# Ten table look-ups by matmul over three batch tiles, and a new order of PE, ACT and DVE work in a one-core DLRM tower

## The chip, the cores and the metric

The kernel runs on one core of one Trainium2 chip. The time is device microseconds of one launch; lower is better. TensorE is called PE here, VectorE DVE, ScalarE ACT, GpSimd POOL, SyncE SP.

## What is computed

```python
# ids: (512, 26); tbl_f: (1000 to 125000 rows, 32); 26 fields, 32 embedding columns
e = stack([tbl_f[ids[:, f]] for f in range(26)], axis=1)            # (512, 26, 32)
layer = lambda x, x0, W, b: einsum('bik,bjk,hij->bhk', x, x0, W) + b # 128 outputs
x1 = layer(e, e, W1, b1)                                            # W1 (128, 26, 26)
x2 = layer(x1, e, W2, b2)                                           # W2 (128, 128, 26)
z = concatenate([x1, x2], axis=1).sum(-1)                           # (512, 256)
h = relu(concatenate([z, dense_ctx], 1) @ W_top1 + b_top1)          # 272 -> 512
h = relu(h @ W_top2 + b_top2)                                       # 512 -> 256
y = h @ W_top3                                                      # (512, 1)
```

## The kernel before

The batch is four tiles of 128 ids. Because z is a sum over the embedding columns, the kernel first forms, for each id, the sums over the 32 columns of all products of three embeddings ("triples"), and multiplies them by weights folded from W1 and W2.

**Start, once.** SP issues its transfers in a fixed order (L272 to L282): ids, W1, W2 in three pieces, `late_ids` broadcast to 125 partitions, seven whole tables of 1000 rows, the two top weights. PE multiplies W2 by W1 field by field (L623); ACT copies each result out of PSUM (L803 to L816). DVE adds the symmetric parts (`hand_over`, L447). When such a part is complete it counts the semaphore `added` up. PE then transposes the folded weights (`transpose_group`, L631) and the results are copied into `fold`: the early upper ones and the LOW ones by ACT (L867, L887), the last upper (HIGH) ones by DVE (L566).

**Rows of the embeddings.** POOL gathers one field of one tile with each indirect DMA (L306), 97 of them in order of tile and field. The seven fields in `LOOKED_UP` of the last tile are not gathered: DVE makes a one-hot of id/8 (`make_one_hot`), PE multiplies it by the table (L645), ACT copies the eight candidate rows out (L873), and DVE masks and sums them (`look_up`, L485 to L498) between tile 1 and tile 2.

**Per tile, DVE.** `multiply_low(n)`: transpose fields 0 to 13 (L402), products of pairs into `pairs` (L372), block-diagonal copy into `diag` (L265). `multiply_high(n)`: `place_fields` for the parts 14 to 21, 22 to 24 and 25, each of which waits for its gathers; after the last of them it counts `diag_ready`; then the upper pairs. Each product is preceded by a tiny memset (L365).

**Per tile, PE.** `make_triples(n, LOW)` and `make_triples(n, HIGH)`: eight runs each of four matmuls (L680) into four PSUM banks in turn; ACT copies each run into `triples` (`copy_triples`, L824). `make_z` (L692, L697, L702), then `layer1` (L721), `layer2` (L737), `layer3` (L747), with ACT between them (`copy_z`, `hidden1` L849, `hidden2` L855, `copy_y`). PE and ACT run the loop body z, layer 1, layer 2, layer 3 of tile n, then all triples of tile n+1, three times, and a last z and tower behind it. For tile 0 the second half of the HIGH triples stands behind the transposes of the HIGH weights (L755 to L761).

Of the kernel before, what the change touches and what calls it, by code (L numbers as in the profile page):

```python
# [5 lines left out]
BATCH = 512  # L6
# [88 lines left out]
LOOKED_UP = [4, 6, 10, 11, 15, 17, 22]  # L95
# [15 lines left out]
def build(nc, ids, late_ids, tables, vecs, dense, w1, w2, wt1, wt2, out):  # L111
# [5 lines left out]
    with ctx:  # L117
# [52 lines left out]
        step_of = sb("step_of", [P, looked], int32)  # L170
# [4 lines left out]
        IDX_AT, BELOW_ROW_AT, HOT_AT, TABLE_AT = (i * looked * P for i in range(4))  # L175
        late_idx = start_up[:, IDX_AT:IDX_AT + looked * P].bitcast(int32)
        not_below = start_up[:, BELOW_ROW_AT:BELOW_ROW_AT + looked * P]
        one_hot = start_up[:, HOT_AT:HOT_AT + looked * P]
        table_sb = start_up[:, TABLE_AT:TABLE_AT + looked * WIDE].rearrange("p (f w) -> p f w", w=WIDE)
# [53 lines left out]
        step_made, masked_made, looked_up = sem("step_made"), sem("masked_made"), sem("looked_up")  # L233
# [7 lines left out]
        WARM_UP = 16  # L241
        W1S_BANK, W1Q_BANK = range(2)
# [3 lines left out]
        BY_DVE = 3  # L246
# [64 lines left out]
        def _(dve):  # L311

            nc.vector.memset(w1q[:], 0.0).then_inc(cleared, 1)
            nc.vector.memset(w1s[:, W1_AT[HIGH]:W1_AT[HIGH] + N_HIGH], 0.0)

# [27 lines left out]

            nc.vector.memset(diag[:], 0.0).then_inc(cleared, 1)
            dve.wait_ge(cleared, 2)
            for g in range(GROUPS):
                nc.vector.memset(diag[EMB * g:EMB * (g + 1), :, g, ONE:THIRD], 1.0)
            nc.vector.memset(emb_t[:, :, ONE:THIRD], 1.0)
            nc.vector.memset(pairs[:, :, ONE_ONE:ONE_ONE + 1], 1.0)
            nc.vector.memset(pairs[:, :, SUMMED[LOW]:SUMMED[LOW] + 1], 1.0)  # L350

            for cols in (slice(0, SPLIT - BASE), slice(MID_STOP - BASE, FIELDS - BASE)):
                nc.vector.memset(fold_t[LOW][:, cols, SUMMED[LOW]:ROWS[LOW]], 0.0)

            nc.vector.memset(fold_t[HIGH][:, BASE:FIELDS, SUMMED[HIGH]:ROWS[HIGH]], 0.0)

            nc.vector.memset(fold_t[HIGH][:, :, 0:N_HIGH], 0.0)
            nc.vector.memset(stacked[:], 0.0).then_inc(zeroed, 1)
# [36 lines left out]
            def place_fields(n, part, and_diag=True):  # L395

                first, stop = PARTS[part]
                by_matmul = sum(first <= f < stop for f in LOOKED_UP) if n == TILES - 1 else 0
# [82 lines left out]
            def look_up():  # L481

                dve.wait_ge(found_made, FOUND_BANKS)
                dve.wait_ge(step_made, 1)
                nc.vector.tensor_tensor(step_mask[:], step_of[:].unsqueeze(2).broadcast_to([P, looked, STEPS]),  # L485
                                        step_no[:].unsqueeze(1).broadcast_to([P, looked, STEPS]),
                                        ALU.is_equal).then_inc(step_made, 1)
                dve.wait_ge(step_made, 2)
                for i in range(looked):
# [4 lines left out]
                for i, f in enumerate(LOOKED_UP):  # L494
                    dve.wait_ge(masked_made, i + 1)
                    last = nc.vector.tensor_reduce(emb[:, TILES - 1, f * EMB:(f + 1) * EMB],
                                                   found[:, i, :].rearrange("p (h k) -> p k h", k=EMB),
                                                   mybir.AxisListType.X, ALU.add)  # L498
                last.then_inc(looked_up, 1)

            def find_steps():

                dve.wait_ge(ids_in, 16)
                for i, f in enumerate(LOOKED_UP):
                    at = (TILES - 1) * FIELDS + f
                    last = nc.vector.tensor_scalar(step_of[:, i:i + 1], idx[:, at:at + 1], STEPS - 1, None, ALU.bitwise_and)
                last.then_inc(step_made, 1)

            find_steps()
# [78 lines left out]
        def _(pe):  # L588
# [54 lines left out]
            pe.wait_ge(tables_in, 16 * looked)  # L643
            for i in range(looked):
                nc.tensor.matmul(tri_ps[:, i // 2, (i % 2) * WIDE:(i % 2 + 1) * WIDE], one_hot[:, i * P:(i + 1) * P],  # L645
                                 table_sb[:, i, :], start=True, stop=True).then_inc(found_ps, 1)

            pe.wait_ge(early_used, len(EARLY_GROUPS))
            for g, (a, b) in enumerate(LOW_GROUPS):
# [3 lines left out]
                if g == LOWEST_GROUPS:  # L653
                    pe.wait_ge(added, LOW_ADDED)
                if g >= len(tower_ps):
# [96 lines left out]
            make_triples(0, HIGH, range(0, RUNS // 2))  # L752
# [28 lines left out]
        def _(act):  # L781
            act.dma_start(dense_sb[:], dense).then_inc(dense_in, 16)
            act.dma_start(wt1d_sb[:], wt1[2 * H:2 * H + DENSE, :]).then_inc(dense_w_in, 16)

            act.wait_ge(vecs_in, 16)
# [32 lines left out]
            def copy_triples(n, t, runs=range(RUNS)):  # L818
                dst = triples[0:ROWS[t], t, FROM[t]:THIRD, :].rearrange("p l (g s) -> p s g l", g=GROUPS)
                for r in runs:  # L820
# [49 lines left out]
            for i in range(FOUND_BANKS):  # L870
# [3 lines left out]
                               tri_ps[:, i, 0:(stop - 2 * i) * WIDE]).then_inc(found_made, 1)  # L874

            act.wait_ge(cleared, 2)
# [14 lines left out]
            copy_triples(0, HIGH, range(0, RUNS // 2))  # L891
            copy_triples(0, HIGH, range(RUNS // 2, RUNS))
# [3 lines left out]
            with act.Fori(0, TILES - 1) as n:  # L896
                copy_z(n)
                hidden1(n)
                hidden2(n)
                copy_y(n)  # L900
                copy_triples(n + 1, LOW)
# [34 lines left out]
```

## Time and profile before

| | us |
|---|---|
| three runs | 171.39, 172.01, 172.06 (median 172.01) |
| profiled execution | 171.33 |
| its span in the trace | 169.5 |
| PE busy (matmul) | 152.6 (90%) |
| DVE busy | 104.4 (62%) |
| ACT busy | 96.5 (57%) |
| POOL busy | 97.7 (58%) |
| mean granted PE clock | 0.97 of full |

Busy times are sums over the whole span. The kernel has two stretches with different limits, the start up to about 58 us and then four tiles of about 30.5 us or less, so each stretch is read by itself. The 1.83 us between the span and the execution's time lie outside the trace's instructions. PE matmuls are pipelined: one lasts 275 ns in the records while the next starts 112 ns after it.

### The profile page before, as it was taken

To read this page: it belongs to the slowest core of one execution; us is meant where nothing else is said; L and a number is where in the kernel's file an instruction comes from. 1 tells how busy PE (TensorE), PEld (TensorE's weight loads), DVE (VectorE), ACT (ScalarE), POOL (GpSimd) and SP (SyncE) were. 2 spreads that over 40 slices of the span, in tenths; PEclk is the share of its full clock that TensorE was granted. 3 is DMA by queue.
4 is the path that set the end of the run, shared out by engine and by line. 5 is a ranking of instruction groups with operands and counts; after the bars stand their busy time and mean duration, and the time that the engine had idled before them with its cause. 6 is when DMAs were issued, how large, how long until landed. Compare 5 with 4: busy or idle time off the path is not lost.

```text
span 169.5 us, 3786 instructions
## 1 busy us (share of the span) xinstructions
PE 152.6 (90%) x1304; PEld 147.2 (87%) x1304; DVE 104.4 (62%) x614; ACT 96.5 (57%) x228; POOL 97.7 (58%) x106
## 2 busy tenths in 40 slices
PE   6799999354998999979999998999999889999984
PEld 6799999244998999959999997899999879999983
DVE  1688829999998994799908836931989920000010
ACT  3079988832897750147997013699901259991021
POOL 6777777777777777777777777777772000000000
PEclk9999999955899999999999999999999999999999
DMA  5975930010100100011011000000100000000000
GB/s 128 387 130 132 260 110 16 12 16 13 18 12 14 19 12 12 12 16 16 12 15 16 12 12 15 12 12 16 15 14 8 0 0 0 0 0 0 4 0 0
DMA packets 6160, 6.33 MB, mean 37 GB/s; under 512 B 2281, under 2 KB 5220, under 8 KB 6146
## 3 DMA queue, kind: packets, MB, share of 16 engines
q1 hardware_dynamic: 2946, 4.50, 8.0%
q0 software_dynamic: 3136, 1.60, 7.4%
q8 instruction: 6, 0.10, 0.2%
q10 hardware_dynamic: 64, 0.07, 0.1%
q14 instruction: 8, 0.07, 0.1%
HBM read 6.16 MB, written 0.00 MB: 36 GB/s over the span
## 4 chain that ended last, share of the span: by engine, by line
PE 65%; issue 12%; DVE 8%; POOL 7%; DMA 5%; ACT 2%
PE tri_ps L680 24%; PE z_ps L692 23%; POOL emb L306 7%; PE h_ps L721 6%; PE h_ps L737 4%; DVE fold_t L447 3%; DMA emb<-in_tbl,idx 3%; PE h_ps L702 2%; PE y_ps L747 1%; DVE emb_t L402 1%; DMA idx<-in_ids 1%; ACT h_sb L855 1%; DVE pairs L372 1%; DVE diag L265 1%; PE h_ps L697 1%
## 5 line engine op out<-in xcount | busy, mean ns | idle before, releaser
L306 POOL DMA_INDIRECT emb<-in_tbl,idx x97 | 96.0, 990 | 29.9 <-issue 29.3
L824 ACT COPY triples<-tri_ps 112x352 f32<-112x352 f32 (+1 forms) x64 | 49.7, 854 | 4.6 <-PE tri_ps L680 4.4
L680 PEld LDWEIGHTS tri_ps<-diag,pairs 128*112 128x112 f32 (+1 forms) x512 | 49.8, 176 | 0.7 <-issue 0.7
L680 PE MATMUL tri_ps<-diag,pairs 128*112 128x108 f32 (+1 forms) x512 | 50.4, 261 | 0.0
L692 PE MATMUL z_ps<-triples,fold 106*128 106x128 f32 (+1 forms) x352 | 40.0, 275 | 0.0
L692 PEld LDWEIGHTS z_ps<-triples,fold 106*128 106x128 f32 (+1 forms) x352 | 39.6, 192 | 0.0
L372 DVE TENSOR_TENSOR pairs<-emb_t 128x384 f32<-128x384 f32 (+13 forms) x108 | 35.6, 399 | 0.2
L402 DVE STREAM_TRANSPOSE emb_t<-emb 128x448 f32<-128x448 f32 (+3 forms) x16 | 9.4, 588 | 23.4 <-DMA emb<-in_tbl,idx 16.9
L579 DVE TENSOR_SCALAR h_sb<-tri_ps,vec_sb 128x128 f32<-128x128 f32 x2 | 0.6, 346 | 27.6 <-PE tri_ps L721 27.6
L265 DVE COPY diag<-emb_t 32x256 f32<-32x256 f32 (+3 forms) x57 | 16.4, 287 | 1.0
L840 ACT ACTIVATE z_sb<-z_ps,b2x 128x128 f32<-128x128 f32 x4 | 1.5, 367 | 26.2 <-PE z_ps L692 26.2
L365 DVE MEMSET gap<- 128x1 f32 x216 | 12.7, 59 | 0.4
L623 PE MATMUL tri_ps<-w1s,w_sb 128*128 128x184 f32 x52 | 12.6, 324 | 0.0
L623 PE MATMUL tri_ps<-w1c,w_sb 128*128 128x168 f32 x52 | 11.7, 306 | 0.0
L447 DVE TENSOR_TENSOR fold_t<-fold_t,cross 128x84 f32<-128x84 f32 (+23 forms) x50 | 11.5, 298 | 0.0
L849 ACT ACTIVATE h_sb<-h_ps,vec_sb 128x128 f32<-128x128 f32 x14 | 4.1, 367 | 11.2 <-PE h_ps L721 8.4
L737 PE MATMUL h_ps<-h_sb,wt_sb 128*128 128x128 f32 x56 | 7.8, 282 | 1.8 <-ACT h_sb L849 1.8
L833 ACT COPY stacked<-triples 12x512 f32<-12x512 f32 (+1 forms) x16 | 9.0, 564 | 0.3
L737 PEld LDWEIGHTS h_ps<-h_sb,wt_sb 128*128 128x128 f32 x56 | 6.8, 191 | 2.6 <-ACT h_sb L849 2.6
L623 PEld LDWEIGHTS tri_ps<-w1c,w_sb 128*128 128x128 f32 x52 | 9.0, 190 | 0.0
L623 PEld LDWEIGHTS tri_ps<-w1s,w_sb 128*128 128x128 f32 x52 | 8.4, 191 | 0.0
L815 ACT COPY cross<-tri_ps 128x168 f32<-128x168 f32 x26 | 8.4, 322 | 0.0
(97 smaller groups left out, 151.0 us busy)
## 6 DMA issues: line engine op xcount, KB each, us to landing
emb<-in_tbl,idx POOLq DMA_INDIRECT x97, 2.4
wt_sb<-in_W_top SPq DMA_DIRECT2D x2, 512.0 KB, 8.5
triples<-in_tbl SPq DMA_DIRECT2D x7, 125.0 KB
w_sb<-in_L_rec_W SPq DMA_DIRECT2D x1, 768.0 KB, 5.8
w_sb<-in_L_rec_W SPq DMA_DIRECT2D x1, 576.0 KB, 7.0
triples<-in_late_ids SPq DMA_DIRECT2D x1, 437.5 KB
w_sb<-in_L_rec_W SPq DMA_DIRECT2D x1, 338.0 KB, 4.3
w_sb<-in_L_rec_W SPq DMA_DIRECT2D x1, 320.0 KB, 7.1
```

The source lines that it names most:

```text
L265: last = copy(diag[rows, :, g, first:stop], emb_t[rows, :, first:stop])
L306: nc.gpsimd.indirect_dma_start(out=emb[:, t, col:col + EMB], out_offset=None, in_=tables[f], in_offset=bass.IndirectOffsetOnAxis(ap=idx[:, ...
L365: nc.vector.memset(gap[:, at:at + 1], 0.0)
L372: last = nc.vector.tensor_tensor(pairs[:, :, at:at + n_i], emb_t[:, :, i:i + n_i], emb_t[:, :, j:j + 1].broadcast_to([P, SLOTS, n_i]), ALU ...
L402: nc.vector.transpose(emb_t[:, :, first:stop].rearrange("p s f -> p f s"), emb[:, n, first * EMB:stop * EMB].rearrange("p (f k) -> p f k", ...
L447: return nc.vector.tensor_tensor(dst, dst, source, ALU.add)
L623: last = nc.tensor.matmul(tri_ps[:, bank, at:at + weights.shape[1]], w2_sb[:, l, :], weights, start=True, stop=True)
L680: last = nc.tensor.matmul(tri_ps[0:ROWS[t], run % BANKS, q * width:(q + 1) * width], pairs[:, s, START[t]:START[t + 1]], diag[:, s, :, :]. ...
L692: last = nc.tensor.matmul(z_ps[:, 0:P], fold[0:ROWS[t], t, l, :], triples[0:ROWS[t], t, l, :], start=(t == LOW and l == FROM[t]), stop=(t ...
L721: last = nc.tensor.matmul(bank[:, cols], weight, x, start=(part == 0 and first), stop=(part == 2), skip_group_check=True)
L737: last = nc.tensor.matmul(bank[:, m * P:(m + 1) * P], wt2_sb[:, c, m * P:(m + 1) * P], h1_sb[:, c, :], start=(c == 0 and (m == 0 or shared ...
L824: nc.scalar.copy(dst[:, r * PER_BANK:(r + 1) * PER_BANK, :, :], tri_ps[0:ROWS[t], run % BANKS, 0:PER_BANK * GROUPS * THIRD].rearrange("p ( ...
```

## The change

- `LOOKED_UP` becomes ten pairs of tile and field: fields 4, 6, 10, 11 of tile 1, and 4, 6, 10 of tiles 2 and 3. Four tables are loaded in place of seven; `late_ids` grows from 7 x 128 to 10 x 128 ids. There are 94 gathers.
- `look_up` runs in two parts: four units before tile 1, six after it, with a small mask operation for each unit. The fifth pair of results goes through `y_ps`.
- Loop body: triples of the next tile, LOW runs 0 and 1, stand between layers 1 and 2, LOW runs 2 and 3 between layers 2 and 3; the rest follows layer 3. ACT's copies are moved alike.
- `copy_triples` writes runs of 16 neighbouring ids (64 bytes) and reads PSUM with a step of 27 elements; before, it read neighbouring elements and wrote each to another 512-byte row. For this the host reorders `ids` within each tile.
- `cross_as_lower` (thirteen LOW hand-overs) moves ahead of `place_fields(0, 1)`. All HIGH triples of tile 0 come before the transposes of the HIGH weights; ACT instead of DVE copies these, behind its triples; `make_z` waits for them (`high_used`) at its start and before its HIGH half.
- Constant memsets of DVE move to its first instructions; ACT zeroes `diag` by a copy of a zero. DVE spreads two instead of three of the four groups of tile 0 (`BY_DVE`), ACT two instead of one.

```diff
-LOOKED_UP = [4, 6, 10, 11, 15, 17, 22]
+TABLE_FIELDS = [4, 6, 10, 11]
+LOOKED_UP = [(1, 4), (1, 6), (1, 10), (1, 11), (2, 4), (2, 6), (2, 10), (3, 4), (3, 6), (3, 10)]
...
+        def found_bank(b):
+            return tri_ps[:, b, :] if b < BANKS else y_ps[:]
...
-        BY_DVE = 3
+        BY_DVE = 2
...
-            for i, f in enumerate(LOOKED_UP):
+            for i, f in enumerate(TABLE_FIELDS):
                 sp.dma_start(table_sb[:, i, 0:STEPS * EMB],
...
-                        if t == TILES - 1 and f in LOOKED_UP:
+                        if (t, f) in LOOKED_UP:
                             continue
...
-                    dve.wait_ge(looked_up, 1)
+                    dve.wait_ge(looked_up, sum(t <= n for t, _ in LOOKED_UP))
...
-            def look_up():
-
-                dve.wait_ge(found_made, FOUND_BANKS)
+            def look_up(units):
+
+                dve.wait_ge(found_made, units[-1] // 2 + 1)
...
+                for i in units:
+                    t, f = LOOKED_UP[i]
+                    at = t * FIELDS + f
+                    nc.vector.tensor_tensor(step_mask[:, i, :], step_of[:, at:at + 1].broadcast_to([P, STEPS]), step_no[:],
+                                            ALU.is_equal).then_inc(mask_made, 1)
...
+            dve.wait_ge(diag_zero, 1)
+            for g in range(GROUPS):
+                last = nc.vector.memset(diag[EMB * g:EMB * (g + 1), :, g, ONE:THIRD], 1.0)
+            last.then_inc(cleared, 1)
...
+            cross_as_lower(range(1, SPLIT)).then_inc(added, 1)
             place_fields(0, 1)
             multiply_middle()
-            cross_as_lower(range(1, SPLIT)).then_inc(added, 1)
             multiply_high(0)
...
-            for g, (a, b) in enumerate(HIGH_GROUPS):
-                dve.wait_ge(high_ps, g + 1)
-                nc.vector.tensor_copy(fold[0:ROWS[HIGH], HIGH, a:b, :].rearrange("p l h -> p (l h)"),
-                                      tower_ps[g][0:ROWS[HIGH], 0:(b - a) * H]).then_inc(high_used, 1)
-
+            look_up(units_of([1]))
             for n in range(1, TILES):
                 multiply_low(n)
                 multiply_high(n)
                 if n == 1:
-                    look_up()
+                    look_up(units_of([2, 3]))
...
             def make_z(n):
 
+                pe.wait_ge(high_used, 1)
                 for t in (LOW, HIGH):
 
+                    if t == HIGH:
+                        pe.wait_ge(high_used, len(HIGH_GROUPS))
                     pe.wait_ge(tri_used, n * (2 * RUNS) + RUNS * (t + 1))
...
             make_triples(0, LOW)
-            make_triples(0, HIGH, range(0, RUNS // 2))
+            make_triples(0, HIGH)
...
                 transpose_group(tower_ps[g], HIGH, a, b).then_inc(high_ps, 1)
-            make_triples(0, HIGH, range(RUNS // 2, RUNS))
-
-            pe.wait_ge(high_used, len(HIGH_GROUPS))
...
                 layer1(n)
+                make_triples(n + 1, LOW, range(0, 2))
                 layer2(n)
+                make_triples(n + 1, LOW, range(2, 4))
                 layer3(n)
-                make_triples(n + 1, LOW)
+                make_triples(n + 1, LOW, range(4, RUNS))
                 make_triples(n + 1, HIGH)
...
+            act.wait_ge(zero_made, 1)
+            nc.scalar.copy(diag[:].rearrange("p s g l -> p (s g l)"),
+                           zero[:].broadcast_to([P, SLOTS * GROUPS * THIRD])).then_inc(diag_zero, 1)
...
-                    nc.scalar.copy(dst[:, r * PER_BANK:(r + 1) * PER_BANK, :, :],
-                                   tri_ps[0:ROWS[t], run % BANKS, 0:PER_BANK * GROUPS * THIRD].rearrange(
-                                       "p (s g l) -> p s g l", g=GROUPS, l=THIRD)[:, :, :, FROM[t]:THIRD]).then_inc(tri_used, 1)
+                    nc.scalar.copy(dst[:, :, r * width:(r + 1) * width],
+                                   tri_ps[0:ROWS[t], run % BANKS, 0:width * THIRD].rearrange(
+                                       "p (b l) -> p l b", l=THIRD)[:, FROM[t]:THIRD, :]).then_inc(tri_used, 1)
```

## Rows read from the trace of the kernel before

**Rows 1.** The page's section 4: shares of the chain that ended last.

```profile
PE 65%; issue 12%; DVE 8%; POOL 7%; DMA 5%; ACT 2%
```

**Rows 2.** Chain in order of time, start-up: start us, us, what.

```profile
19.90 5.38 DMA emb<-in_tbl,idx
...
53.09 0.44 DVE fold_t L447
```

**Rows 3.** The same chain, from the HIGH transposes to the last z.

```profile
53.58 0.65 PE z_ps L631 x4
...
55.31 2.99 PE tri_ps L680 x32
58.30 9.84 PE z_ps L692 x88
...
72.59 0.38 ACT h_sb L849
73.01 2.06 PE h_ps L737 x16
75.09 0.64 ACT h_sb L855 x2
75.77 0.60 PE y_ps L747 x4
76.37 12.45 PE tri_ps L680 x128
88.82 9.84 PE z_ps L692 x88
...
149.85 9.84 PE z_ps L692 x88
```

**Rows 4.** Busy time by stretch around the first triples; after POOL comes PEclk.

```profile
30.00:33.50 3.50, 1.08 (x5) 0.60 (x4) 3.50 (x35) 3.19 (x7) 2.63 (x3) 1.00 0.09 14
33.50:37.00 3.50, 1.59 (x8) 1.62 (x9) 3.34 (x33) 0.82 (x2) 2.59 (x4) 0.50 0.11 15
...
40.20:43.70 3.50, 3.06 (x15) 3.06 (x16) 3.29 (x23) 1.85 (x5) 2.58 (x4) 0.50 0.09 13
43.70:47.00 3.30, 3.30 (x35) 3.30 (x35) 3.30 (x25) 2.91 (x5) 2.38 (x4) 1.00 0.09 16
```

**Rows 5.** The same view in the start; the last two columns are DMA share and GB/s.

```profile
9.00:13.00 4.00, 4.00 (x30) 3.93 (x30) 3.13 (x4) 3.33 (x20) 3.09 (x4) 1.00 0.78 123
```

**Rows 6.** DVE in order of time, its first transpose: start us, us, line, idle before.

```profile
25.30 1.07 DVE L402 STREAM_TRANSPOSE emb_t<-emb 128x448 f32<-128x448 f32 x1 [3.35 <-DMA emb<-in_tbl,idx]
```

**Rows 7.** DVE in order of time: ends of three tiles' placing, and the look-up's sums.

```profile
41.94 0.61 DVE L265 COPY diag<-emb_t 32x32 f32<-32x32 f32 x3
...
71.97 0.92 DVE L265 COPY diag<-emb_t 32x32 f32<-32x32 f32 x4
...
80.79 3.70 DVE L496 TENSOR_REDUCE emb<-w_sb 128x32 f32<-128x256 f32 x7
...
105.67 0.91 DVE L265 COPY diag<-emb_t 32x32 f32<-32x32 f32 x4
```

**Rows 8.** DVE busy from its work on tile 1 to that tile's `diag_ready`.

```profile
56.40:72.90 16.50, 12.73 (x55) 1.00 0.09 14
```

**Rows 9.** POOL in order of time: gathers 48, 71, 78 and 94.

```profile
64.22 0.94 POOL L306 DMA_INDIRECT emb<-in_tbl,idx  x1 [0.30 <-issue]
...
93.55 1.28 POOL L306 DMA_INDIRECT emb<-in_tbl,idx  x1 [0.30 <-issue]
...
102.91 0.95 POOL L306 DMA_INDIRECT emb<-in_tbl,idx  x1 [0.30 <-issue]
...
123.59 1.24 POOL L306 DMA_INDIRECT emb<-in_tbl,idx  x1 [0.30 <-issue]
```

**Rows 10.** ACT groups by line and shape: count, busy us, mean ns, idle before.

```profile
L824 ACT COPY triples<-tri_ps 106x432 f32<-106x432 f32 x32 | 25.0, 929 | 2.2 <-PE tri_ps L680 2.2
...
L887 ACT COPY fold<-z_ps 112x512 f32<-112x512 f32 x2 | 1.2, 590 | 2.7 <-PE z_ps L631 2.7
```

More of the change, by code:

```diff
@@ L169, in build @@
         step_no = sb("step_no", [P, STEPS], int32)
-        step_of = sb("step_of", [P, looked], int32)
+        step_of = sb("step_of", [P, TILES * FIELDS], int32)
+        zero = sb("zero", [P, 1])
         step_mask = sb("step_mask", [P, looked, STEPS])
@@ L175, in build @@
         IDX_AT, BELOW_ROW_AT, HOT_AT, TABLE_AT = (i * looked * P for i in range(4))
+        in_tables = len(TABLE_FIELDS)
         late_idx = start_up[:, IDX_AT:IDX_AT + looked * P].bitcast(int32)
@@ L178, in build @@
         one_hot = start_up[:, HOT_AT:HOT_AT + looked * P]
-        table_sb = start_up[:, TABLE_AT:TABLE_AT + looked * WIDE].rearrange("p (f w) -> p f w", w=WIDE)
+        table_sb = start_up[:, TABLE_AT:TABLE_AT + in_tables * WIDE].rearrange("p (f w) -> p f w", w=WIDE)
         found = w2_sb[:].rearrange("h l o -> h (l o)")[:, 0:looked * WIDE].rearrange("p (f w) -> p f w", w=WIDE)
@@ L232, in build @@
         found_ps, found_made = sem("found_ps"), sem("found_made")
-        step_made, masked_made, looked_up = sem("step_made"), sem("masked_made"), sem("looked_up")
+        step_made, mask_made = sem("step_made"), sem("mask_made")
+        masked_made, looked_up = sem("masked_made"), sem("looked_up")
+        zero_made, diag_zero = sem("zero_made"), sem("diag_zero")
         z1_ps = h2_ps[:, TOP2:TOP2 + P]
@@ L311, in _ @@
         def _(dve):
+            nc.vector.memset(zero[:], 0.0).then_inc(zero_made, 1)
             nc.vector.memset(w1q[:], 0.0).then_inc(cleared, 1)
             nc.vector.memset(w1s[:, W1_AT[HIGH]:W1_AT[HIGH] + N_HIGH], 0.0)
+            nc.vector.memset(emb_t[:, :, ONE:THIRD], 1.0)
+            nc.vector.memset(pairs[:, :, ONE_ONE:ONE_ONE + 1], 1.0)
+            nc.vector.memset(pairs[:, :, SUMMED[LOW]:SUMMED[LOW] + 1], 1.0)
+            for cols in (slice(0, SPLIT - BASE), slice(MID_STOP - BASE, FIELDS - BASE)):
+                nc.vector.memset(fold_t[LOW][:, cols, SUMMED[LOW]:ROWS[LOW]], 0.0)
+            nc.vector.memset(fold_t[HIGH][:, BASE:FIELDS, SUMMED[HIGH]:ROWS[HIGH]], 0.0)
+            nc.vector.memset(fold_t[HIGH][:, :, 0:N_HIGH], 0.0)
+            nc.vector.memset(stacked[:], 0.0).then_inc(zeroed, 1)
             dve.wait_ge(w1_in, 16)
@@ L342, in _ @@
             last.then_inc(w1c_made, 1)
[L344 to L358, printed above, removed]
             free_gap = iter(range(GAPS))
@@ L397, in place_fields @@
                 first, stop = PARTS[part]
-                by_matmul = sum(first <= f < stop for f in LOOKED_UP) if n == TILES - 1 else 0
+                by_matmul = sum(t == n and first <= f < stop for t, f in LOOKED_UP)
                 dve.wait_ge(emb_in[n][part], 16 * (stop - first - by_matmul))
                 if by_matmul:
-                    dve.wait_ge(looked_up, 1)
+                    dve.wait_ge(looked_up, sum(t <= n for t, _ in LOOKED_UP))
                 nc.vector.transpose(emb_t[:, :, first:stop].rearrange("p s f -> p f s"),
@@ L479, in make_one_hot @@
                                                ALU.is_lt, ALU.mult).then_inc(one_hot_made, 1)
-            def look_up():
-                dve.wait_ge(found_made, FOUND_BANKS)
+            def look_up(units):
+                dve.wait_ge(found_made, units[-1] // 2 + 1)
                 dve.wait_ge(step_made, 1)
[L485 to L489, printed above, removed]
+                for i in units:
[3 more added lines that the diff above has]
+                                            ALU.is_equal).then_inc(mask_made, 1)
+                for i in units:
+                    dve.wait_ge(mask_made, i + 1)
                     let_pool_read()
@@ L493, in look_up, with units_of @@
                                             ALU.mult).then_inc(masked_made, 1)
-                for i, f in enumerate(LOOKED_UP):
+                for i in units:
+                    t, f = LOOKED_UP[i]
                     dve.wait_ge(masked_made, i + 1)
[L496 to L499, printed above, removed]
+                    nc.vector.tensor_reduce(emb[:, t, f * EMB:(f + 1) * EMB],
+                                            found[:, i, :].rearrange("p (h k) -> p k h", k=EMB),
+                                            mybir.AxisListType.X, ALU.add).then_inc(looked_up, 1)
+            def units_of(tiles):
+                return [i for i, (t, _) in enumerate(LOOKED_UP) if t in tiles]
             def find_steps():
                 dve.wait_ge(ids_in, 16)
[L504 to L507, printed above, removed]
+                nc.vector.tensor_scalar(step_of[:], idx[:], STEPS - 1, None, ALU.bitwise_and).then_inc(step_made, 1)
+            dve.wait_ge(diag_zero, 1)
+            for g in range(GROUPS):
+                last = nc.vector.memset(diag[EMB * g:EMB * (g + 1), :, g, ONE:THIRD], 1.0)
+            last.then_inc(cleared, 1)
             find_steps()
@@ L642, in _ @@
             pe.wait_ge(one_hot_made, 1)
[L643 to L646, printed above, removed]
+            pe.wait_ge(tables_in, 16 * in_tables)
+            for i, (_, f) in enumerate(LOOKED_UP):
+                nc.tensor.matmul(found_bank(i // 2)[:, (i % 2) * WIDE:(i % 2 + 1) * WIDE], one_hot[:, i * P:(i + 1) * P],
+                                 table_sb[:, TABLE_FIELDS.index(f), :], start=True, stop=True).then_inc(found_ps, 1)
             pe.wait_ge(early_used, len(EARLY_GROUPS))
@@ L654, in _ @@
                     pe.wait_ge(added, LOW_ADDED)
+                    pe.wait_ge(found_made, FOUND_BANKS)
                 if g >= len(tower_ps):
@@ L818, in copy_triples @@
             def copy_triples(n, t, runs=range(RUNS)):
-                dst = triples[0:ROWS[t], t, FROM[t]:THIRD, :].rearrange("p l (g s) -> p s g l", g=GROUPS)
+                dst = triples[0:ROWS[t], t, FROM[t]:THIRD, :]
+                width = PER_BANK * GROUPS
                 for r in runs:
@@ L873, in _ @@
                 nc.scalar.copy(found[:, 2 * i:stop, :].rearrange("p f w -> p (f w)"),
-                               tri_ps[:, i, 0:(stop - 2 * i) * WIDE]).then_inc(found_made, 1)
-            act.wait_ge(cleared, 2)
+                               found_bank(i)[:, 0:(stop - 2 * i) * WIDE]).then_inc(found_made, 1)
             act.wait_ge(emb_ready, 1)
@@ L890, in _ @@
             copy_triples(0, LOW)
-            copy_triples(0, HIGH, range(0, RUNS // 2))
-            copy_triples(0, HIGH, range(RUNS // 2, RUNS))
+            copy_triples(0, HIGH)
+            for g, (a, b) in enumerate(HIGH_GROUPS):
+                act.wait_ge(high_ps, g + 1)
+                nc.scalar.copy(fold[0:ROWS[HIGH], HIGH, a:b, :].rearrange("p l h -> p (l h)"),
+                               tower_ps[g][0:ROWS[HIGH], 0:(b - a) * H]).then_inc(high_used, 1)
             act.wait_ge(zeroed, 1)
@@ L898, in _ @@
                 hidden1(n)
+                copy_triples(n + 1, LOW, range(0, 2))
                 hidden2(n)
+                copy_triples(n + 1, LOW, range(2, 4))
                 copy_y(n)
-                copy_triples(n + 1, LOW)
+                copy_triples(n + 1, LOW, range(4, RUNS))
                 copy_triples(n + 1, HIGH)
@@ L925 @@
     vecs = [np.asarray(inputs[name]).reshape(-1, P) for name in ("b_top1", "b_top2", "W_top3", "L0_rec_b1", "L0_rec_b2")]
-    late_ids = np.asarray(inputs["ids"])[(TILES - 1) * P:, LOOKED_UP].T.reshape(1, -1)
-    args = [arg("ids"), arg("late_ids", late_ids), [arg(f"tbl_{f}") for f in range(FIELDS)], arg("vectors", np.concatenate(vecs).T)]
+    ids = np.asarray(inputs["ids"]).reshape(TILES, SLOTS, GROUPS, FIELDS).transpose(0, 2, 1, 3).reshape(BATCH, FIELDS)
+    late_ids = np.stack([ids[t * P:(t + 1) * P, f] for t, f in LOOKED_UP]).reshape(1, -1)
+    args = [arg("ids", ids), arg("late_ids", late_ids), [arg(f"tbl_{f}") for f in range(FIELDS)], arg("vectors", np.concatenate(vecs).T)]
     args += [arg("dense_ctx", np.asarray(inputs["dense_ctx"]).T), arg("L0_rec_W1"),
```

## The prediction

> **What bounds the kernel now.** I read the shares of the chain first [rows 1]: PE holds 65% of it, and DVE with POOL, DMA and unexplained issue time the rest. The chain in order of time splits this in two. Up to 53.53 us it runs through POOL's gathers and then DVE [rows 2]: the 14th gather, started at 19.90, has landed at 25.28, and from there DVE works through to the last hand-over, which ends at 53.09 + 0.44. After it, PE alone with short ACT steps [rows 3]: 1.73 us of transposes (53.58 to 55.31), 2.99 of HIGH triples, z of tile 0 at 58.30, and then three equal iterations of 30.52 us (58.30, 88.82, ..., 149.85). From the last z to the end of the span it is 169.5 - 149.85 = 19.65, and 1.83 more lie outside the span (171.33 measured). So the sum is start + 3 iterations + 19.65 + 1.83. The profiled execution is 0.68 under the median of the runs, 172.01.
>
> **Iteration: interleaved triples.** PE idles between layers 1 and 2 and between 2 and 3, where the chain names ACT [rows 3]. ACT's step behind layer 1 begins at 72.59 and layer 2 at 73.01, 0.42 later; the one behind layer 2 at 75.09 and layer 3 at 75.77, 0.68 later. A matmul's record of 0.275 ends 0.163 after its successor could have started (z: 9.84 us for 88, that is 0.112 each), so PE's own loss is 0.58 and 0.84, 1.42 together. Two triple runs last 2 x 8 x 0.098 = 1.57 (12.45 us for 128 matmuls are 0.097 each), more than ACT's four or two activations, so both gaps are covered. ACT then copies these runs under layer 2 (16 matmuls, 1.8 us): even at the old pace of one run in 0.78 the two copies are over before layer 2 is. The price is two more changes between kinds of work, with waits on three semaphores; I take 0.12 for both, bounded by 0 and 0.5. Gain 1.3 an iteration (0.9 to 1.5), 3.9 for three. The last tower has no next triples and stays as it is. The two waits on `high_used` are long satisfied from the second tile on and cost nothing or some hundredths, inside that bound.
>
> **Start, first term: loads.** Late ids and tables move at some 123 GB/s [rows 5], and the 14th gather takes 5.38 from start to use [rows 2], against 2.76 at most for a gather without such company (the 78th starts at 102.91, the spread of its field, with the transpose already done, at 105.67) [rows 7, 9]. The change loads three tables fewer (375 KB) and 187.5 KB more late ids; 187.5 KB at 123 GB/s are 1.5 us, by which that queue empties sooner. I take all of it for the 14th gather: bounds 0 (late ids are what slows the gathers, and there are more of them) and 2.6 (no company at all). What DVE has to do before that point stays covered. The one-hots grow from 896 to 1280 columns, about 0.9 us more, and wait for a longer late-id load, but the diagonal's memset goes to ACT, which does nothing then but wait for the vectors, and the other memsets move into DVE's wait for W1. DVE stood idle for 3.35 us before that gather [rows 6]; 1.5 of this is used up. If late ids land over 1 us later than I think, that cover is gone and costs as much.
>
> **Start, second term: DVE.** `diag_ready` of tile 0 stood at 41.94 + 0.61 = 42.55 [rows 7]. It gets 1.5 earlier by the gather and 0.6 by three fewer spreads (0.2 each): 40.45. Moving the thirteen hand-overs ahead of the parts swaps two things that both precede this point, so it changes nothing in the sum; it lets PE transpose the last LOW groups sooner, so that the first triples need wait for `diag_ready` alone. The last hand-over falls to 53.53 - 2.1 = 51.4.
>
> **Start, third term: PE and its clock.** The 64 triple matmuls of a tile come to 12.45 [rows 3] at the full clock. PE's granted clock was 0.50 between 33.5 and 43.7 us, after PE had been busy for only 1.08 of 3.5 us; it was back at 1.00 from 43.7, after PE had been busy for 3.06 of 3.5 us [rows 4]. That is 1.2 and 2.4 GHz. The ten look-ups keep PE busy 1.3 us longer and the LOW transposes come sooner, but there remain gaps, so I let the clock fall at some point and return at the same 43.7: of 40.5 to 43.7, half is lost, 1.6. The bounds are 0 (it never falls) and 3.3 (half speed until 47). The triples end at 40.5 + 12.45 + 1.6 = 54.55. Since all HIGH triples now precede the HIGH transposes, PE and no longer DVE sets this: 51.4 is long past. With 1.73 of transposes z of tile 0 starts at 56.3, not 58.30. ACT's first HIGH copy (0.6, as the 512-wide copy of a PSUM bank [rows 10]) fits under the later transposes, the rest under the LOW half of z, 42 of 88 matmuls, 4.7 us. Gain 2.0.
>
> **ACT's copies of triples.** Before, 432 elements took 929 ns; a 512-element copy with neighbouring writes 590 [rows 10]. Per element, less about 0.15 fixed, 1.8 against 0.9 ns. The new form has neighbouring writes and a step of 108 bytes in its reads; no row shows such a read from PSUM by ACT. Bounds: 0.9 ns, a faster copy, and above 1.8 ns, slower than before. PE's pace is 0.75 to 0.79 a run, which the old form just kept, so a faster copy gains nothing in the sum. I take 1.3 or below, no effect.
> The Trainium skill (SBUF — State Buffer, Door 1: The DMA port swizzle) says that SBUF accesses crossing to a new 16-byte line each time pay a penalty, and that PSUM has 8-byte lines. The old rows agree with the first half: writes to another row each time cost double. By the second half the new reads would pay in turn; if just as much as the writes did, nothing would change.
>
> **What could be late next.** Tile 1's triples are wanted 14.3 after z starts (72.59 - 58.30), at 70.6. DVE is the candidate: 51.4, plus four look-ups, then 12.7 of busy time [rows 8] that need wait for no gather any more. A look-up is 0.53 for the sum (3.70 for seven) [rows 7] and some 0.45 for mask and product, so 3.9; 51.4 + 3.9 + 12.7 with small gaps = 68.3. From the start of gather 78 to the end of its spread it was 106.58 - 102.91 = 3.67; gather 48 (64.22 [rows 9], the last of tile 1 now) would allow 67.9. Tile 2 is wanted at 70.6 + 29.2 = 99.8; gather 71 (93.55, say 94.3 as DVE's work delays POOL) gives 98.0. Tile 3 is wanted at 129.0; gather 94 (123.59, say 124.1) gives 127.8. All three are in time, by 1 to 2 us. The order moved for them matters: with the old counts of gathers, tile 2's last would stop PE at 106.6.
> Behind the look-ups' waits in DVE's queue stands `multiply_low`; the second group, six look-ups or 5.9 us, comes after tile 1's upper pairs (about 73.5) and ends at 79.4, before PE releases `pairs` LOW.
>
> **Sum.** 56.3 + 3 x 29.2 + 19.65 + 1.83 = 165.4 against 171.33, 5.9 less. From the median, 172.0 - 5.9 = **166.1 us**.
>
> **Rivals.**
> (a) *The clock does not fall, or the loads empty sooner.* z then starts at 54.7, and the gathers become the bound: triples of tile 3 not before 127.8, which leaves 29.2 - 14.3 = 14.9 to the last z and 19.65 + 1.83: 164.2, with the 0.7 to the median 164.9. For it: the look-ups fill a PE gap. Against: two gaps of about 2 us remain. 15%.
> (b) *The gathers or DVE are late.* Each next triple stands now in the middle of the tower, and PE stops there with layers 2 and 3 queued behind. If DVE's extra work delays POOL twice as much as I allow, or the look-ups cost 1 us each, one to 2.5 us come back, once and not per tile, since gathers run at their own pace: 167 to 168.6. 17%.
> (c) *The start gives nothing.* The 14th gather lands as before and the clock returns only at 47: triples begin at 42, end at 42 + 12.45 + 2.5, z at 58.7; only the iterations gain: 168.5. 9%.
> (d) *Slower: strided reads of PSUM.* If a read with a step costs twice what a write with one did, about 2.6 ns an element, a HIGH copy takes 1.1 us and a LOW one 0.9 where PE makes a run in 0.75 and 0.79. With four banks between them PE loses some 2.5 us a tile at least: 10 in all, 176. It decides from about 2.1 ns, where the loss eats the 5.9. For it: the page's second half. Against: nothing but that it would have to be more than the writes' price. 5%.
> (e) *The change does not do what it says*: ACT, strictly in order, has its copies of runs 0 and 1 before `hidden2`, and PE waits for `hidden2` as before. That needs copies of over 1 us, or a late first copy; then the 3.9 shrinks to 1.3: 168.7. 4%.
> The forecast keeps 50%. Range 164.0 to 168.8: it holds (a), most of (b), (c) and (e), and the bounds of clock and loads, but not (d). A measurement of this kernel tells about 0.5% from nothing; faster by more than that 0.94, within it 0.02, slower 0.04.
>
> **What would show it.** Right: iterations of 29.2 between the starts of z in the chain; no ACT steps between layers 1, 2 and 3 except in the last tile; z of tile 0 near 56; a granted clock of 0.50 that ends near 43.7; ACT's 432-element copy at or below 929 ns; the first 14 fields transposed near 23.8. Wrong: PE at L680 waiting for DVE's spread or a gather in the middle of a tower (b), z's HIGH half waiting for ACT (d), DVE's first transpose still at 25.3 (c), or a chain that goes through POOL at the last tile (a).

## The result and the profile after

| | before | changed |
|---|---|---|
| runs | 171.39 to 172.06 | 164.52, 165.29, 165.40, 166.01 |
| median | 171.93 | 165.34 |
| profiled execution, its span | 171.33, 169.5 | 166.01, 164.2 |
| DVE / ACT busy | 104.4 / 96.5 | 101.5 / 84.0 |

The ratio is 0.9621 with an interval of 0.9572 to 0.9669: 6.6 us less, where the prediction said 5.9 and 166.1. A second group of five runs gave 0.9679 (0.9663 to 0.9695), median 166.00. Medians are over all runs of a group; ratios are over its fast runs, which leaves out those over 1.5% above the fastest of their kernel. The changed kernel's profiled execution happens to be its longest of the first four; span against span the gain is 5.3 us.

The shares of the chain after, from the page; the answer to [rows 1]:

```profile
PE 73%; POOL 9%; issue 8%; DVE 5%; DMA 3%; ACT 1%
```

The chain of the changed kernel in order of time, from the first z to the second, and the later ones; the answer to [rows 3]:

```profile
57.47 9.83 PE z_ps L704 x88
...
68.64 3.06 PE h_ps L733 x24
71.70 1.57 PE tri_ps L689 x16
73.27 1.80 PE h_ps L749 x16
75.07 1.57 PE tri_ps L689 x16
76.64 0.53 PE y_ps L759 x4
77.17 9.30 PE tri_ps L689 x96
86.46 9.84 PE z_ps L704 x88
...
115.48 9.84 PE z_ps L704 x88
...
144.49 9.84 PE z_ps L704 x88
```

ACT has left the chain between the layers; each piece of PE starts where the one before ends. From z to z it is 29.0 (86.46 to 115.48 to 144.49) in place of 30.52, and 19.71 remain behind the last, as before. So 144.49 against 149.85 is made of 3 x 1.5 = 4.5 from the loop and 58.30 - 57.47 = 0.83 from the start. The working predicted 3.9 and 2.0.

Start-up of the changed kernel, busy time by stretch (answer to [rows 4, 5]; columns as there):

```profile
9.00:13.00 4.00, 4.00 (x31) 4.00 (x31) 0.55 (x5) 3.42 (x21) 3.09 (x4) 1.00 0.70 140
```

```profile
30.00:33.50 3.50, 2.28 (x11) 1.67 (x9) 3.46 (x43) 2.66 (x6) 2.69 (x3) 1.00 0.08 13
33.50:37.00 3.50, 1.45 (x9) 1.06 (x9) 3.50 (x41) 3.01 (x6) 2.58 (x4) 0.79 0.12 16
...
40.20:43.70 3.50, 2.71 (x14) 2.35 (x13) 3.36 (x26) 2.81 (x7) 2.59 (x4) 0.50 0.10 16
43.70:47.00 3.30, 3.30 (x26) 3.30 (x25) 3.30 (x25) 1.05 (x3) 2.48 (x3) 0.69 0.07 12
```

DVE of the changed kernel in order of time (answer to [rows 6, 7]): the one-hot's first step, the first transpose, and the last spread of tiles 0, 1, 2 and 3.

```profile
15.18 0.89 DVE L481 TENSOR_SCALAR triples<-triples,first_row_f 125x1280 f32<-125x1280 int32 x1 [5.41 <-DMA triples<-in_late_ids]
24.77 1.07 DVE L408 STREAM_TRANSPOSE emb_t<-emb 128x448 f32<-128x448 f32 x1 [2.93 <-DMA emb<-in_tbl,idx]
40.73 0.41 DVE L275 COPY diag<-emb_t 32x32 f32<-32x32 f32 x2
68.37 0.92 DVE L275 COPY diag<-emb_t 32x32 f32<-32x32 f32 x4
98.11 0.93 DVE L275 COPY diag<-emb_t 32x32 f32<-32x32 f32 x4
127.94 0.80 DVE L275 COPY diag<-emb_t 32x32 f32<-32x32 f32 x4
```

The gathers of tile 0 in the chain: two of POOL's instructions, and the 14th gather from its start to its landing (answer to [rows 2]).

```profile
14.86 1.33 POOL emb L316
...
16.49 1.98 POOL emb L316
...
21.27 3.47 DMA emb<-in_tbl,idx
```

The first triples, PE in order of time:

```profile
41.38 14.56 PE L689 MATMUL tri_ps<-diag,pairs 128*112 128x108 f32 x128 [0.79 <-ACT diag L275]
```

The reader is to see three things. The 14th gather is used only 0.53 us sooner than before (24.77 for 25.30), although it lands 3.47 us after its start in place of 5.38: it starts 1.37 us later (21.27 for 19.90). The clock falls later than before but also returns later, within 43.7 to 47.0, so that the 128 matmuls take 14.56 in place of 12.45. And tile 3's last field is ready at 128.74, when PE wants it at 129.72: under 1 us of slack.

### The profile page after: what moved, and what is told of

It reads as the page before. It is cut to its first block, busy times and chain, and to the rows that moved or that the text cites. A ratio compares the mean times of both kernels' runs of the same rounds, so it can differ in the third digit from the quotient of the medians.

```text
span 164.2 us, 3816 instructions
## 1 busy us (share of the span) xinstructions
PE 153.4 (93%) x1310; PEld 148.5 (90%) x1310; DVE 101.5 (62%) x619; ACT 84.0 (51%) x237; POOL 96.2 (59%) x103
## 4 chain that ended last, share of the span: by engine, by line
PE 73%; POOL 9%; issue 8%; DVE 5%; DMA 3%; ACT 1%
PE tri_ps L689 32%; PE z_ps L704 24%; POOL emb L316 9%; PE h_ps L733 7%; PE h_ps L749 4%; PE h_ps L714 2%; DMA emb<-in_tbl,idx 2%; DVE fold_t L453 2%; DVE emb_t L408 1%; DMA idx<-in_ids 1%; PE y_ps L759 1%; PE h_ps L709 1%; PE tri_ps L733 1%; DVE pairs L378 1%; DVE diag L275 1%
## 5 line engine op out<-in xcount | busy, mean ns | idle before, releaser
L316 POOL DMA_INDIRECT emb<-in_tbl,idx x94 | 94.5, 1006 | 28.9 <-issue 28.3
L689 PE MATMUL tri_ps<-diag,pairs 128*112 128x108 f32 (+1 forms) x512 | 53.1, 266 | 0.8 <-ACT diag L275 0.8
L689 PEld LDWEIGHTS tri_ps<-diag,pairs 128*112 128x112 f32 (+1 forms) x512 | 52.0, 181 | 1.9 <-issue 1.9
L840 ACT COPY triples<-tri_ps 112x352 f32<-112x352 f32 (+1 forms) x64 | 31.1, 486 | 18.2 <-PE tri_ps L689 17.9
L587 DVE TENSOR_SCALAR h_sb<-tri_ps,vec_sb 128x128 f32<-128x128 f32 x2 | 0.6, 347 | 24.8 <-PE tri_ps L733 24.8
L275 DVE COPY diag<-emb_t 32x256 f32<-32x256 f32 (+3 forms) x54 | 15.2, 282 | 0.9
L733 PE MATMUL h_ps<-z_sb,wt_sb 128*128 128x128 f32 x56 | 7.5, 282 | 0.0
```

The source lines that it names most:

```text
L275: last = copy(diag[rows, :, g, first:stop], emb_t[rows, :, first:stop])
L316: nc.gpsimd.indirect_dma_start(out=emb[:, t, col:col + EMB], out_offset=None, in_=tables[f], in_offset=bass.IndirectOffsetOnAxis(ap=idx[:, ...
L689: last = nc.tensor.matmul(tri_ps[0:ROWS[t], run % BANKS, q * width:(q + 1) * width], pairs[:, s, START[t]:START[t + 1]], diag[:, s, :, :]. ...
L733: last = nc.tensor.matmul(bank[:, cols], weight, x, start=(part == 0 and first), stop=(part == 2), skip_group_check=True)
L840: nc.scalar.copy(dst[:, :, r * width:(r + 1) * width], tri_ps[0:ROWS[t], run % BANKS, 0:width * THIRD].rearrange("p (b l) -> p l b", l=THI ...
```

## Experiments

All times below are medians. e1 to e4 ran together (before: 172.65), e5 to e7 with a repeat of the changed kernel (before: 171.69), e9 and e10 together (before: 172.16). The kernel before differs by 1 us between the groups, so across groups the ratios are compared. The changed kernel did not run beside e1 to e4; its ratios in its two groups are 0.9621 and 0.9679.

**e1: ACT's copies of triples as before.** Only the access pattern and the order of the ids go back.

```diff
-                    nc.scalar.copy(dst[:, :, r * width:(r + 1) * width],
+                    nc.scalar.copy(dst[:, r * PER_BANK:(r + 1) * PER_BANK, :, :],
...
```

> The changed kernel with only the copies of triples in their old form (neighbouring reads from PSUM, writes to another 512-byte row each) and the ids in their old order. Theory: ACT's pace does not matter, PE sets it: copies of 780 and 930 ns again in place of 454 and 518, iterations between the z of 29.0 us as now, time within 0.4 us of the changed kernel. Rival: the interleaving lives on the faster copies, since ACT has two of them ahead of hidden2; then layer 3 waits again and each iteration grows by 0.3 us or more, 1 us or more in all.

166.14, ratio 0.9664 (0.9597 to 0.9730), between the two ratios of the changed kernel. ACT groups by shape, e1 first, the changed kernel second (the answer to [rows 10]):

```profile
L839 ACT COPY triples<-tri_ps 106x432 f32<-106x432 f32 x32 | 25.1, 959 | 0.0
```

```profile
L840 ACT COPY triples<-tri_ps 106x432 f32<-106x432 f32 x32 | 16.6, 518 | 7.6 <-PE tri_ps L689 7.6
```

The copies nearly double and the loop does not notice: its last two iterations are 29.0 long in e1 too. In the start they enter the chain. e1's chain, in order of time:

```profile
41.09 4.53 PE tri_ps L689 x24
...
48.79 7.85 ACT triples L839 x10
56.63 0.43 ACT fold L908
57.19 10.09 PE z_ps L704 x88
```

ACT, which starts late behind three copies of LOW weights, works off its backlog at 0.78 a run and is what the first z waits for. No loss shows in this trace: from the first triple to the first z it is 16.10 us in e1 (41.09 to 57.19) and 16.09 in the changed kernel (41.38 to 57.47). The intervals of the ratios overlap too.

**e2: no interleaving.** The changed kernel with its loop bodies on PE and ACT as before.

```diff
                 layer1(n)
-                make_triples(n + 1, LOW, range(0, 2))
                 layer2(n)
-                make_triples(n + 1, LOW, range(2, 4))
                 layer3(n)
-                make_triples(n + 1, LOW, range(4, RUNS))
+                make_triples(n + 1, LOW)
...
```

> The changed kernel with its loop body in the old order (all triples of the next tile behind layer 3), all else kept. Theory: PE's two gaps come back, 1.5 us an iteration, so 30.5 us from z to z and 4.4 us more in all. Rival: most of the gain came from the start; then under 1.5 us more.

170.69, ratio 0.9871 (0.9821 to 0.9922). Its chain, from a run of 171.09:

```profile
58.05 9.83 PE z_ps L704 x88
...
88.55 9.84 PE z_ps L704 x88
```

30.5 from z to z: the gain of 1.5 an iteration is the interleaving's, undone by undoing it. The whole time agrees: the ratio is 0.019 to 0.025 above the changed kernel's two, that is 3.3 to 4.3 us, where 4.4 were expected. What the start gives alone stays open: the ratio leaves some 2 us for it, the first z at 58.05 against 58.30 only 0.25, and the runs of the kernel before spread over 3.3 us in this group.

**e3: interleaving alone.** The kernel before with nothing but the new loop bodies (the reverse of e2's diff, on both engines).

> The kernel before with only the loop body of the changed one. Theory: the gathers in their old counts hold it: triples of tile 2 are wanted near 101.9 us and its last field is spread at 106.6, so PE stops 4.7 us in the middle of that tower and the whole is no faster than before (171.3 to 172.5, ratio 0.997 to 1.003), although the iterations without a stop take 29.0. Rival: gathers are no bound, 4.4 us less than before.

175.12, ratio 1.0159 (1.0091 to 1.0227): slower than before, and by more than either theory allowed. PE of e3 around tile 2's placing, in order of time, and busy time by stretch (columns as in [rows 4]):

```profile
101.66 2.05 PE L721 MATMUL h_ps<-z_sb,wt_sb 128*128 128x128 f32 x16
107.86 3.32 PE L680 MATMUL tri_ps<-diag,pairs 128*112 128x108 f32 x16 [4.15 <-DVE diag L265]
110.97 3.31 PE L737 MATMUL h_ps<-h_sb,wt_sb 128*128 128x128 f32 x16
```

```profile
101.90:107.80 5.90, 1.81 (x16) 1.62 (x15) 4.47 (x21) 1.14 (x4) 4.38 (x6) 0.93 0.09 12
107.80:114.00 6.20, 6.14 (x31) 6.14 (x32) 5.16 (x36) 1.54 (x2) 4.98 (x5) 0.52 0.10 13
```

PE stops for 4.15 us in the middle of the tower, as foreseen, for the 26th field of tile 2. But the granted clock then falls to its lower level, and the next 6 us run at half: 16 matmuls of triples in 3.32 in place of 1.57, layer 2 in 3.31 in place of 1.80. From the z of tile 1 to that of tile 2 it is 36.2 us in place of 29.0: 7.2 lost for a stop of 4.15. Tile 1 had already cost 2.2, for a stop of 1.91 behind DVE at the same place; there the granted clock stayed at 1.00. Before the change the field of tile 2 had come just in time behind the tower: spread at 106.58, triples from 106.89. Without the rest of the change, the look-ups spread over tiles 1 to 3 above all, the interleaving is a loss.

**e4: HIGH weights of tile 0 in the old order.** Half of the HIGH triples behind the transposes; DVE, not ACT, copies the weights, ahead of its look-ups.

```diff
-            make_triples(0, HIGH)
+            make_triples(0, HIGH, range(0, RUNS // 2))
...
+            make_triples(0, HIGH, range(RUNS // 2, RUNS))
...
+                nc.vector.tensor_copy(fold[0:ROWS[HIGH], HIGH, a:b, :].rearrange("p l h -> p (l h)"),
...
             look_up(units_of([1]))
...
```

> The changed kernel with the HIGH weights of tile 0 in their old order: second half of the HIGH triples behind the transposes, and DVE instead of ACT copies them out. Theory: PE's sum up to the first z is the same, but DVE waits for the transposes before its look-ups, so diag_ready of tile 1 moves from 69.3 to about 73.8 while it is wanted at 71.7: 2 us more than the changed kernel. Rival: this order is neutral, within 0.4 us.

167.00, ratio 0.9691 (0.9629 to 0.9753): 0.9 over e1's median, and by the ratios 0.2 to 1.2 us over the changed kernel. DVE in order of time:

```profile
54.49 0.69 DVE L578 COPY fold<-z_ps 106x512 f32<-106x512 f32 x1 [1.85 <-PE z_ps L644]
...
72.68 0.94 DVE L275 COPY diag<-emb_t 32x32 f32<-32x32 f32 x4
```

Tile 1 is ready at 73.62, as expected (73.8), against 69.29; the first iteration, 1.2 longer than the others, shows it. The delay did not reach the expected 2 us, because z of tile 0 itself started 1.1 later here, which the expectation had put at nothing: span against span e4 is 2.3 us longer (166.5 for 164.2), 1.1 of it in the start. The time lost is inside the noise of this group; the mechanism is in the trace.

**e5: PE kept busy.** 27 spare matmuls of the identity in PE's idle stretches ahead of the first triples.

```diff
...
                 if g == 0:
+                    keep_warm(10, z_ps)
                     pe.wait_ge(added, LOWEST_ADDED)
                 if g == LOWEST_GROUPS:
+                    pe.wait_ge(found_made, FOUND_BANKS)
+                    keep_warm(8)
                     pe.wait_ge(added, LOW_ADDED)
-                    pe.wait_ge(found_made, FOUND_BANKS)
...
+            keep_warm(9, tri_ps[:, 0, :])
             make_triples(0, LOW)
```

> The changed kernel with spare matmuls of the identity in PE's three idle stretches ahead of the first triples (10 before the first LOW transposes, 8 before the last, 9 before the triples; each about 0.22 us). They go into banks that are free then. Theory: the granted clock stays at 1.00, the triples of tile 0 take 12.5 in place of 14.4 us and z of tile 0 starts near 55.4 in place of 57.5; then the gathers hold the last tile (its last field is spread at 128.7), so that only about 1 us of the 2.1 is left at the end. Rival: the clock falls all the same, or the spare matmuls delay the transposes by what they save: no change, or slower by some tenths.

164.77, ratio 0.9591 (0.9575 to 0.9607), where the changed kernel itself had 166.00 in this group. Busy time by stretch, and the end of the chain:

```profile
33.50:37.00 3.50, 3.38 (x31) 3.17 (x29) 3.50 (x32) 2.50 (x6) 2.74 (x3) 1.00 0.15 23
37.00:40.80 3.80, 3.53 (x30) 3.34 (x30) 3.51 (x18) 2.01 (x7) 2.89 (x4) 1.00 0.07 13
```

```profile
122.34 0.94 POOL emb L316
123.59 2.36 DMA emb<-in_tbl,idx
128.48 1.52 PE tri_ps L691 x13
...
143.49 9.84 PE z_ps L706 x88
```

The clock stays at 1.00. z of tile 0 starts at 54.7, 2.6 sooner (0.8 of it, at most, because this run's first transpose came at 23.96), and z of the last tile at 143.49, only 1.0 sooner: up to tile 3's last field the chain now runs through POOL's gathers. That is the predicted rival (a), made to happen.

**e6 and e7: the loads.** e6 holds the top weights back until 14 gathers have landed; e7 broadcasts the late ids to 128 partitions, not 125.

```diff
...
+            sp.wait_ge(emb_in[0][0], 16 * SPLIT)
             sp.dma_start(wt2_sb[:], wt2.rearrange("(c p) n -> p c n", p=P)).then_inc(top_in, 16)
```

```diff
-            sp.dma_start(late_idx, late_ids.broadcast_to([TABLE_PARTS, looked * P])).then_inc(late_ids_in, 16)
+            all_rows = triples[:].rearrange("p t l s -> p (t l s)")[:, IDX_AT:IDX_AT + looked * P].bitcast(int32)
+            sp.dma_start(all_rows, late_ids.broadcast_to([P, looked * P])).then_inc(late_ids_in, 16)
```

> The changed kernel with the two loads of the top weights (1 MB) held back until the 14 gathers of tile 0 have landed. If these loads are what the 14th gather stands behind, DVE's first transpose moves from 24.8 to 23 or less and z of tile 0 by as much or a little less. If the late ids and the tables are what slows the gathers, it stays within 0.5 us of 24.8.

> The changed kernel with the late ids broadcast to 128 partitions in place of 125 (three rows more, read by nobody). The predicted term was 187.5 KB at 123 GB/s. Theory: the 125-row loads move at a third of the speed of the 128-row ones, so with 128 rows the late ids land at 12 us or sooner in place of 15.2, DVE's wait of 5.4 us for them shrinks by 3 or more, and the 14th gather is used near 23. Rival: the speed is that of reading one source row again and again, and nothing moves.

164.75, ratio 0.9614 (0.9589 to 0.9639), and 165.12, ratio 0.9627 (0.9609 to 0.9644). DVE in order of time, e6 and then e7; two of POOL's gathers in e7; and e7's busy time by stretch:

```profile
22.80 1.07 DVE L409 STREAM_TRANSPOSE emb_t<-emb 128x448 f32<-128x448 f32 x1 [0.56 <-DMA emb<-in_tbl,idx]
```

```profile
12.13 0.89 DVE L482 TENSOR_SCALAR triples<-triples,first_row_f 125x1280 f32<-125x1280 int32 x1 [2.12 <-DMA triples<-in_late_ids]
...
23.12 1.07 DVE L409 STREAM_TRANSPOSE emb_t<-emb 128x448 f32<-128x448 f32 x1 [1.04 <-DMA emb<-in_tbl,idx]
```

```profile
12.49 1.33 POOL emb L317
...
14.13 1.29 POOL emb L317
```

```profile
9.00:13.00 4.00, 4.00 (x30) 3.80 (x30) 1.65 (x9) 3.18 (x19) 3.09 (x4) 1.00 0.92 287
```

Either edit alone brings the first transpose from 24.8 to about 23. In both the 14th gather (started at 20.43 and 20.73) is used 2.4 us after its start. The median of all gathers, from start to landing, is 2.4 as well, so a second such edit has little left to win there. With three more rows the late ids land 3 us sooner and the rate of that stretch is 287 for 140 GB/s. Part of that rate is the top weights, which SP reaches at 9.00 here and at 12.20 in the changed kernel. The sooner landing agrees with a rule of the Trainium skill (DMA: Bandwidth & Descriptors, Why a DMA increments its semaphore by 16 and not by 1): a transfer uses the largest number of engines up to 16 that divides the outer dimension of both its sides, so 5 for 125 and 16 for 128. z of tile 0 starts 1.9 sooner in e7's profile, and 3.9 in e6's, more than the transposes give: in that one the clock stayed at 1.00, while e6's other runs had it at 0.969 to 1.00. Both kernels reach z of the last tile at 142.8 and 143.2, and their chains run through POOL's gathers up to the last field of tile 2.

**e9: the three together** (with 1, 6 and 8 spare matmuls), **and e10: e9 without three gathers of tile 1**, whose embeddings are zeros.

> The changed kernel with three edits together: late ids over 128 partitions, top weights held back until the 14 gathers have landed, spare matmuls (1, 6 and 8) in PE's idle stretches ahead of the first triples. Each alone left the z of the last tile at 142.6 to 143.3 us, 14.9 after its last field was ready. Theory: the gathers hold it, so the three together give no more than the best of them: z of tile 0 at 53 to 54, z of the last tile at 142.3 to 142.8, median 164.0 to 164.6, with less spread from run to run since the clock no longer falls. Rival: the edits add up, 2.5 us or more under the changed kernel.

> The same kernel with three gathers of tile 1 (fields 0, 1 and 2) left out; their embeddings are zeros, so this part of the computation is missing. It takes 3.8 us from POOL and lets every later gather start sooner. Theory: the gathers were the bound, PE and DVE of tile 1 become it, z of the last tile near 141.2 and 1.2 to 1.8 us less than with them. Rival: something else holds the last tiles; no change.

e9: 164.77, ratio 0.9589 (0.9553 to 0.9624). e10: 162.71, ratio 0.9476 (0.9436 to 0.9516). z in the chain, e9 and then e10:

```profile
84.71 9.84 PE z_ps L708 x88
...
142.81 9.84 PE z_ps L708 x88
```

```profile
54.10 9.83 PE z_ps L711 x88
...
83.09 9.84 PE z_ps L711 x88
...
141.12 9.84 PE z_ps L711 x88
```

The edits do not add up: e9 is no faster than e5 or e6. Nor are its runs closer together, as expected: they spread over 0.8 us at a clock of 1.00. With three gathers fewer every iteration is 29.0 from the first, and 1.7 us come off the last z. The gathers are the bound of e9, here already at tile 1, whose last gather starts at 64.85 and whose triples start at 69.70 in its chain. Beside the changed kernel's 0.9679 in their own group, e5, e6 and e7 (0.9591 to 0.9627) beat both kernels; e10 is no such version, as it leaves work out.

## Why the prediction was right, and where it was not

**Iterations.** Right in mechanism, a little small in size: 1.5 us each in place of 1.3. The term that was mis-sized is the price of the two extra changes of work, put at 0.12 with a bound of 0: the pieces in the chain follow each other without a gap. The two gaps themselves, put at 0.58 and 0.84, gave 0.47 and 0.96 (from layer 2's start to layer 3's 2.76 before, of which layer 2 now takes 1.80), and layer 3 is 0.07 shorter. e2 shows that the gain goes when the interleaving goes.

**Start, loads: the step that failed.** I took 1.5 us for the 14th gather, from 187.5 KB less at 123 GB/s. It was 0.53, inside the bounds of 0 and 2.6. The loads did end sooner: the rate falls below 60 GB/s at 24.5 us before and at 23.5 in the changed kernel, and the gather is used 3.50 us after its start in place of 5.40. What failed is the step from there: I let the gather start at 19.90 as before, and it started at 21.27, since POOL's 10th and 11th gathers lasted 1.33 and 1.98 us in place of 0.94. POOL's pace in the start was not in my sum. These two lie beside DVE's one-hots (15.18 to 17.66); in e7, where the one-hots come at 12.13 to 14.61, the long gathers are those at 12.49 and 14.13. Part of it is the run: the trace of the kernel before has no such gather, e3's, with the same start, has two (1.13 and 1.58, the 14th gather at 20.52). That DVE's work causes it is not shown apart.

Nor did all company go. The SP queue reached the 1 MB of top weights sooner, at 12.20 instead of 15.08 us. SP of the kernel before and of the changed one in order of time:

```profile
15.08 1.00 SPq L281 DMA_DIRECT2D wt_sb<-in_W_top  x1
```

```profile
12.20 0.90 SPq L291 DMA_DIRECT2D wt_sb<-in_W_top  x1
```

Without that load the gather takes 2.4 from start to use (e6), 1.1 less than in the changed kernel. In e7 SP reaches it sooner still, at 9.00, and the gather takes 2.4 too, which fits a price set by the loads that still run while the gather is under way.

**Start, DVE.** Right: `diag_ready` at 40.73 + 0.41 = 41.14, which is 42.55 - 0.53 - 0.6 to within 0.3. Missed: ACT now spreads half of the groups and is done 0.1 later than DVE (at 41.25), and the first triple starts at 41.38, 0.24 behind DVE.

**Start, PE and clock.** That PE and not DVE sets the first z was right, and that the clock falls and costs about half of what is left of the stretch. I had it return at 43.7 as before. It returned some 2 us later (a mean of 0.69 over 43.7 to 47.0), and the triples lost 14.56 - 12.45 = 2.1 in place of 1.6. Against the forecast z of tile 0 is 1.2 late: 1.0 by the gather, 0.2 by the first triple's wait behind DVE, 0.5 by the clock, less 0.3 on DVE's work and 0.2 on the transposes, which took 1.53 and not 1.73. So the start gave 0.83 and not 2.0. The clock differs between runs of the same kernel (mean 0.969, 0.989, 0.979 and 0.990 in the runs of 166.01, 165.40, 165.29 and 164.52 us). The clock covers part of their spread at most: the runs of 165.40 and 164.52 have it almost alike. At one clock throughout, the changed kernel's second group (0.969) spread over 0.4 us, e5 (1.00) over 0.6.

**ACT's copies.** "No effect" held: in the loop (e1), and in the start, where the old copies take PE's place in the chain without making it longer. Strided reads cost nothing: 432 elements in 518 ns, less 0.15 fixed, are 0.85 ns each, the low end of my bound. So rival (d) is dead (its 1.1 and 0.9 us a copy had also left out the fixed 0.15). What the Trainium skill (SBUF — State Buffer, Door 1: The DMA port swizzle) says of PSUM's 8-byte lines, that access which is not contiguous slows down matmuls, does not carry over to ACT reading PSUM with a step of 108 bytes; the measurement decides.

**What is late next.** Ready times were put at 68.3, 98.0 and 127.8 for tiles 1 to 3; they were 69.29, 99.04 and 128.74, each about 1 us later, still in time by 2.4, 1.7 and 1.0. The reason is again POOL's start: gathers 48, 71 and 94 began at 65.60, 95.37 and 125.20, 1.4, 1.1 and 1.1 after the 64.22, 94.3 and 124.1 that I had taken. The 1.37 us lost in the start stayed with every later gather. That the old counts of gathers would stop PE at 106.6 was right (e3: the first triple at 107.9), but the prediction did not say that such a stop also brings the clock down.

**Rivals.** (a) did not happen in the changed kernel but does as soon as the start gets faster (e5, e6, e7, e9). (b) and (e) did not. Part of (c) did: the start gave 0.83. The errors had opposite signs, +1.2 in the start and -0.6 in the loop, so that the profiled execution came out at 166.01 for a sum of 165.4; the rest of the distance to the median is the spread of the runs. That the total is better than its parts is luck.

## What to carry to other kernels

Work of the next tile between two dependent layers removes the waits of the current one only as far as its inputs are early: compute for each tile when it is wanted and when its last transfer is ready, since a stop in the middle of a tower can cost more than its own length (e3). When an edit shortens a DMA queue, ask what the queue reaches sooner, and whether the engine that issues the waiting transfer keeps its own pace. When several edits each win the same microsecond, look for the bound that they share before adding them up.

## What was not expected of the hardware

- ACT reads PSUM with a step at full speed (518 ns for 432 elements), while writes to another 512-byte row of SBUF each cost about twice as much (929 ns).
- A stop of 4.15 us brought PE's clock to half for the following 6 us (e3), in the middle of a loop that ran at 1.00 otherwise.
- Three more rows in one transfer, 128 for 125, made it land 3 us sooner (e7: used from 12.13 for 15.18).
- POOL's gather instructions, 0.94 us each, lasted up to 1.98 us beside DVE's one-hots in the changed kernel, and every later gather started later (21.27 for 19.90 at the 14th, 125.20 for 123.59 at the last).
